# Semaphores cleared a stage later, credits given by TensorE, MoE lists in four passes, and another split of the shared expert's low parts

### What does this kernel compute?

```python
x = x + 0.5 * ffn(layernorm(x))      # 16 experts choose 512 tokens each by sigmoid score; plus a shared expert
x = x + attn(layernorm(x))           # gated linear attention, then MoE
x = x + 0.5 * ffn(layernorm(x))      # the same ffn weights again

def ffn(h):                          # E=16, F=1024, shared F=512
    scores = sigmoid(h @ gate_w.T); topk_score, topk_ids = top_k(scores.T, 512)
    eo = (silu(h[ids] @ gw + gb) * (h[ids] @ up_w + up_b)) @ down_w + down_b
    return scatter_add(eo * topk_score) + shared(h)

def moe(x):                          # E=8, top 2 of 8 per token, capacity 1280 per expert, F=1024
    probs = softmax(x @ router_W + router_b); top 2 per token, normalised
    for e in experts:                # the first 1280 tokens, in order, that chose e
        out[tok] += gate * (gelu(x[tok] @ W1[e] + b1[e]) @ W2[e] + b2[e])
```

### Which lines change?

1. **Clearing.** A scope's end only notes its semaphores in `Scope.left`. `Scope.free_left` clears them all in GpSimd's program of the next stage: behind its first memset in `ffn_front` and in `attention`, behind the gathers for experts 0 and 1 in `run_experts`, and once at the very end. The second meeting of the engines (L78) is gone.
2. **SP's order.** In `attention` the five constant loads stand ahead of `last.wait(sp)`, and all loads of rows behind it. In `ffn_front` of `f2` the load of `masks` moves ahead of `last.wait(sp)`.
3. **Credits.** The eight increments move from the start of VectorE's program to the start of TensorE's.
4. **Low parts.** `act_lo` of steps 0 and 1 is formed by VectorE (that of step 1 ahead of `first_bracket`), of steps 2 to 23 by GpSimd, of 24 to 31 by VectorE.
5. **MoE lists.** Four passes of two experts with 64 lanes and 20 rows. `rows_hot` is one `tensor_tensor` of 20x2x32 elements, `move` four of 320, `lanes_hot` two of 64x32, against a table `number` that GpSimd makes. A product has 40 columns. `place` has 2 instructions for an expert. The gates' arithmetic (L886 to L891) moves ahead of the wait for the prefix sums. The three later passes lie at the steps of `LANES_AT`, `SLOTS_AT`, `PLACE_AT`, `IDS_AT`; GpSimd waits for the second pass's ids in its program for expert 0.

```diff
     def clear(self):
-        if self.sems:
-            self.nc.clear_and_free_semaphores(self.sems)
-            self.nc.all_engine_barrier()
+        Scope.left += self.sems
+    @staticmethod
+    def free_left(nc):
+        if Scope.left:
+            nc.clear_and_free_semaphores(Scope.left)
+            Scope.left = []
...
+        POOL_FROM, POOL_TO = LAG, LISTS + 4
...
-            for n in range(LISTS):
+            for n in range(POOL_FROM, POOL_TO):
                 pool.wait_ge(act_hi_done, n + 1)
...
                 if n == LAG:
+                    activation_low(n - 1)
                     first_bracket()
                     compare()
...
-                if n - 1 >= LISTS and n - 1 < STEPS:
+                if n == 1 or POOL_TO <= n - 1 < STEPS:
                     activation_low(n - 1)
...
-    LANES, RUN = 32, 8
+    LANES, RUN, EG = 64, 8, 2
...
-    def rows_hot(self, dve, g, r0, r1):
-        for r in range(r0, r1):
-            ins = dve.tensor_scalar(self.row_hot[:, r], self.row[:, g], float(r), None, ALU.is_equal)
-        return ins
+    def rows_hot(self, dve, g):
+        shape = [P, self.R, self.EG, T]
+        return dve.tensor_tensor(self.row_hot[:], self.row[:, g].unsqueeze(1).to_broadcast(shape),
+                                 self.number[:, 0:self.R].unsqueeze(2).to_broadcast(shape), ALU.is_equal)
...
-    def lanes_hot(self, dve, g, l0, l1):
-        for i in range(l0, l1):
-            ins = dve.tensor_scalar(self.hot[:, :, i], self.lane[:, g], float(i), None, ALU.is_equal)
-        return ins
+    def lanes_hot(self, dve, g, f):
+        return dve.tensor_tensor(self.hot[:, f], self.lane[:, g, f].unsqueeze(1).to_broadcast([P, self.LANES, T]),
+                                 self.number[:], ALU.is_equal)
...
+        pool.tensor_copy(self.planes.number[:], self.cst[:, C_IOTA:C_IOTA + lanes].unsqueeze(2).to_broadcast([P, lanes, T])
+                         ).then_inc(self.const_done, 1)
...
+        LANES_AT = {(0, 16): (1, 0), (0, 17): (1, 1), (1, 2): (2, 0), (1, 3): (2, 1), (1, 7): (3, 0), (1, 8): (3, 1)}
+        SLOTS_AT = {(0, 19): 1, (1, 5): 2, (1, 10): 3}
+        PLACE_AT, IDS_AT = {(0, 20): 1, (1, 6): 2, (1, 11): 3}, {(0, 22): 1, (1, 9): 2, (1, 14): 3}
...
                 gather_tile(j)
+            Scope.free_left(nc)
...
-                if planes and e == 2:
-                    pool.wait_ge(lists_done, 1)
+                if planes and e in (0, 2):
+                    pool.wait_ge(lists_done, 3 if e else 1)
...
+            pe.sem_inc(raw_lo, RAW0)
+            pe.sem_inc(xt_done, XT0)
+            pe.sem_inc(act_done, ACT0)
+            pe.sem_inc(down_done, DOWN0)
+            pe.sem_inc(raw_hi, RAW0)
+            pe.sem_inc(out_done, OUT0 * NT)
+            pe.sem_inc(landed, 2)
+            pe.sem_inc(read_out, READ0)
...
+            def later_lists(e, st):
+                if (e, st) in LANES_AT:
+                    g, f = LANES_AT[e, st]
+                    planes.lanes_hot(dve, g, f)
+                    if f:
+                        listing.step(planes.rows_hot(dve, g))
+                        planes.move(dve).then_inc(planes_done, 1)
+                if (e, st) in PLACE_AT:
+                    g = PLACE_AT[e, st]
+                    dve.wait_ge(slots_done, g)
+                    planes.place(dve, second_slots, g, gather_ids, range(planes.EG)).then_inc(placed, 1)
+                    dve.wait_ge(placed, g)
```

More of the change, by code:

```diff
@@ L56 @@
 class Scope(ExitStack):
+    left = []
     def __init__(self, nc, tag):
@@ L283, in _ @@
             sp.dma_start(gz, gate_w).then_inc(gz_in, 16)
-            last.wait(sp)
+            if last.asked:
+                sp.dma_start(masks[:], consts[:, C_SAME:C_SAME + 2 * P + T]).then_inc(masks_in, 16)
+                last.wait(sp)
             for g in range(0 if last.asked else 1, G):
                 sp.dma_start(tiles(x_all, g), rows_of(x_in, g)).then_inc(x_in_s[g], 16)
-            sp.dma_start(masks[:], consts[:, C_SAME:C_SAME + 2 * P + T]).then_inc(masks_in, 16)
+            if not last.asked:
+                sp.dma_start(masks[:], consts[:, C_SAME:C_SAME + 2 * P + T]).then_inc(masks_in, 16)
             sp.dma_start(raw[:], shared_w.rearrange("f p w -> p f w")).then_inc(w_in, 16)
@@ L754, in place @@
     def place(self, dve, slots, g, gather_ids, experts):
[L756 to L757 removed]
+        out = gather_ids[:].rearrange("p (g f) j -> p g f j", f=self.EG)[:, g]
+        slots = slots.rearrange("p (j q) f -> p j q f", q=P // self.LANES)
         for f in experts:
[L759 removed]
+            for q in range(P // self.LANES):
                 ins = dve.tensor_scalar(out[q * self.LANES:(q + 1) * self.LANES, f, :],
@@ L864, in vector_planes @@
         dve.tensor_tensor(self.ratio[:], largest[:, 1], largest[:, 0], ALU.subtract).then_inc(self.gate_asked, 1)
+        share = self.share
+        dve.wait_ge(self.gate_ready, 1)
+        own.step(dve.tensor_scalar(share[:, 1], self.ratio[:], 1.0, None, ALU.add))
+        own.step(dve.reciprocal(share[:, 0], share[:, 1]))
+        own.step(dve.tensor_tensor(share[:, 1], share[:, 0], self.ratio[:], ALU.mult))
+        for c, hot_c in enumerate((gate, tie)):
+            own.step(dve.tensor_tensor(hot_c[:], hot_c[:], share[:, c, :].unsqueeze(1).to_broadcast([P, E, T]), ALU.mult))
+        dve.tensor_tensor(self.shown[:].rearrange("p t e -> p e t"), gate[:], tie[:], ALU.add).then_inc(self.gate_shown, 1)
         dve.wait_ge(self.const_done, 1)
@@ L879, in vector_planes @@
         own.step(dve.tensor_copy(planes.lane[:].rearrange("p g f t -> p (g f) t"), self.lane_i[:]))
-        own.step(planes.rows_hot(dve, 0, 0, planes.R))
-        planes.move(dve, 0, planes.R).then_inc(self.moved_done, 1)
-        planes.lanes_hot(dve, 0, 0, planes.LANES).then_inc(self.hot_done, 1)
-        share = self.share
-        dve.wait_ge(self.gate_ready, 1)
-        own.step(dve.tensor_scalar(share[:, 1], self.ratio[:], 1.0, None, ALU.add))
-        own.step(dve.reciprocal(share[:, 0], share[:, 1]))
-        own.step(dve.tensor_tensor(share[:, 1], share[:, 0], self.ratio[:], ALU.mult))
-        for c, hot_c in enumerate((gate, tie)):
-            own.step(dve.tensor_tensor(hot_c[:], hot_c[:], share[:, c, :].unsqueeze(1).to_broadcast([P, E, T]), ALU.mult))
-        dve.tensor_tensor(self.shown[:].rearrange("p t e -> p e t"), gate[:], tie[:], ALU.add).then_inc(self.gate_shown, 1)
+        own.step(planes.rows_hot(dve, 0))
+        planes.move(dve).then_inc(self.moved_done, 1)
+        planes.lanes_hot(dve, 0, 0)
+        planes.lanes_hot(dve, 0, 1).then_inc(self.hot_done, 1)
         dve.tensor_scalar(planes.counts[:], summed[:, :, T - 1], float(MOE_CAP), None, ALU.min)
@@ L1514, in _ @@
                 sp.dma_start(dst, src).then_inc(const_in, 16)
-            for i in range(1, len(LOADS)):
+            last.wait(sp)
+            for i in range(len(LOADS)):
                 load(i)
```

113 lines of the change are left out of this document (49 added, 64 removed).

### Where does the old version spend its time?

How to read it: one execution, slowest core, us unless ns; L and a number is a source line. 1 busy time by engine, 2 the same in 40 slices (tenths; PEclk the granted TensorE clock), 3 DMA queues, 4 the chain that set the end, 5 groups by cost and what they waited for, 6 DMA issues and landing times. The chain is left out here.

```text
span 2370.8 us, 38149 instructions
## 1 busy us (share of the span) xinstructions
PE 2214.9 (93%) x13596; PEld 1931.6 (81%) x13596; DVE 1680.5 (71%) x3681; ACT 902.3 (38%) x1673; POOL 884.7 (37%) x920
## 2 busy tenths in 40 slices
PE   6998999999999699947999999968998999999998
PEld 5887888888889477736889999967887888888887
DVE  5785777777777588865766666645776777777775
ACT  5221333333333477722333333335222333333332
POOL 4201233333322589813524444434201333232332
PEclk9998999999999799968999999989998999999999
DMA  5003455355443411113424444443013445444442
GB/s 181 28 28 115 117 126 135 110 141 127 118 134 79 124 59 41 39 51 83 87 51 85 84 86 86 66 106 103 32 36 119 134 111 145 126 119 129 127 134 45
DMA packets 154108, 228.05 MB, mean 96 GB/s; under 512 B 33344, under 2 KB 104512, under 8 KB 153920
## 3 DMA queue, kind: packets, MB, share of 16 engines
q1 hardware_dynamic: 103664, 158.42, 21.5%
q0 software_dynamic: 39936, 55.93, 13.6%
q10 hardware_dynamic: 10320, 11.27, 1.4%
HBM read 171.16 MB, written 54.39 MB: 95 GB/s over the span
## 5 line engine op out<-in xcount | busy, mean ns | idle before, releaser
L1184 ACT ACTIVATE me_act_f<-me_in,me_bias 128x512 f32<-128x512 f32 (+1 forms) x192 | 119.2, 621 | 298.0 <-PE me_in L142 295.5
L1184 ACT ACTIVATE f2e_silu<-f2e_in,f2e_bias 128x512 f32<-128x512 f32 (+1 forms) x136 | 90.3, 664 | 340.5 <-PE f2e_in L142 293.1
L1184 ACT ACTIVATE f1e_silu<-f1e_in,f1e_bias 128x512 f32<-128x512 f32 (+1 forms) x136 | 90.3, 664 | 339.9 <-PE f1e_in L142 291.7
L140 PE MATMUL f2e_in<-f2e_xt_hi,f2e_w_hi 128*128 128x512 f32 (+1 forms) x544 | 208.5, 383 | 4.0 <-DVE f2e_xt_lo L1252 2.3
L140 PE MATMUL f1e_in<-f1e_xt_hi,f1e_w_hi 128*128 128x512 f32 (+1 forms) x544 | 208.5, 383 | 3.9 <-DVE f1e_xt_lo L1252 2.3
L142 PE MATMUL f1e_in<-f1e_xt_hi,f1e_w_lo 128*128 128x512 f32 (+1 forms) x544 | 207.8, 382 | 0.0
L142 PE MATMUL f2e_in<-f2e_xt_hi,f2e_w_lo 128*128 128x512 f32 (+1 forms) x544 | 207.7, 382 | 0.0
L141 PE MATMUL f1e_in<-f1e_xt_lo,f1e_w_hi 128*128 128x512 f32 (+1 forms) x544 | 207.4, 381 | 0.0
L141 PE MATMUL f2e_in<-f2e_xt_lo,f2e_w_hi 128*128 128x512 f32 (+1 forms) x544 | 207.1, 381 | 0.0
L140 PE MATMUL me_down<-me_w_hi,me_act_hi 128*128 128x256 f32 x640 | 184.0, 288 | 0.0
L141 PE MATMUL me_down<-me_w_lo,me_act_hi 128*128 128x256 f32 x640 | 180.2, 282 | 0.0
(11 more groups left out here) (459 smaller groups left out, 7001.0 us busy)
## 6 DMA issues: line engine op xcount, KB each, us to landing
f_raw<-in_ffn_w SPq DMA_DIRECT2D x256, 384.0 KB, 3.6
m_raw<-in_moe_w SPq DMA_DIRECT2D x64, 256.0 KB, 2.9
f1s_x_all<-in_x SPq DMA_DIRECT2D x8, 512.0 KB, 7.4
after_ffn<-f1s_out SPq DMA_DIRECT2D x8, 512.0 KB, 2.9
after_moe<-ma_x_all SPq DMA_DIRECT2D x32, 128.0 KB, 1.7
m_h<-ma_h SPq DMA_DIRECT2D x32, 128.0 KB, 1.7
f2s_x_all<-after_moe SPq DMA_DIRECT2D x8, 512.0 KB, 7.9
out<-f2s_out SPq DMA_DIRECT2D x8, 512.0 KB, 3.1
```

The costliest lines, as they stand in the source:

```text
L140: pe.matmul(out, lh, rh, start=first, stop=False, skip_group_check=True)
L1184: act.activation(dst[:, st % 2, 0:n], ps_in[st % 2][0][:, 0:n], func, bias=bias[:, b, f:f + 1]).then_inc(silu_done, 1)
```

### What were the times without the change?

| | us |
|---|---|
| median of 3 runs | 2378.57 |
| lowest, highest | 2375.07, 2379.89 |
| profiled execution, own time | 2372.61 |
| its span (first to last instruction) | 2370.8 |
| TensorE busy in the span | 2214.9 (93%) |
| VectorE busy | 1680.5 (71%) |
| mean granted TensorE clock | 0.961 of 2.4 GHz |

### What happened to the run time?

Change in run time: -1.0%.

The changed kernel took 2351.55 us (median; 2348.44 to 2353.55), the kernel before 2376.82 in the same series. The ratio is 0.9895, 95% interval 0.9882 to 0.9909, some 25 us. A second series of the unchanged file gave 0.9907 (0.9890 to 0.9923). I had forecast 2359. The profiled execution took 2348.44, its span is 2346.6, 24.2 shorter than before.

What follows compares the result with a forecast made beforehand. TensorE was busy 93% of the span, so time could come only from its 156 us idle or low clock. Terms summed to −19.2, 2353.4 by the profiled execution, forecast as 2359 for the median; range 2350 to 2370.

Steps and rivals of the forecast that it cites:

- low parts: First steps of f1s and f2s: TensorE's wait for GpSimd's act_lo goes, −3.6 us; steps 20 to 23 count 0.
- later passes: Three narrow list passes replace one: 18.3 us against 15.8, so +2.5, bounds −2 to +8.
- ends of stages: Clearing, second meeting, credits and load order at the stages' ends: −1.6 −2.0 −1.8 −0.3 −1.2, 6.9 us faster.
- first pass: First MoE list pass: fewer VectorE instructions and narrower products, gates ahead cost 1.5; −11.2 us (−7 to −12.5).
- f1s to f1e, f2s to f2e: TensorE saves the 1.0 meeting, issues the credits itself, nets about 0.8 each: −1.6 for both (−1 to −2).
- f1e to ma: Constants go out some 4 us earlier, so rows land quicker: −2.0, bounds 0 and −3.5.
- ma to me: Clear and meeting (1.0) and VectorE's eight credits (0.7) both go from VectorE's path: −1.8.
- me to f2s: Same pattern as at the start of ma, with only one small load moved: −0.3 (0 to −1).
- end: End of the kernel: one clear replaces five drains of three closing scopes, −1.2 (−0.8 to −1.4).
- the rows of `ma` landing before 789.22 − 2: Sign at the start of ma: VectorE has the rows of x more than 2 us before the old 789.22.
- the cheaper passes: Rival, list passes: a 40-column product takes 0.074 and the clock doesn't fall, 9.7 less, 2350; chance 0.12.
- the stage ends that give nothing: Rival: the drain is the landing; without the −2.0, the −0.3 and half the others, −14.6, 2364; chance 0.20.

Runs made afterwards that it cites:

- after: The changed kernel, all five edits against the kernel before: 2351.55 us, ratio 0.9895.
- after_again: The changed kernel, unchanged, run and profiled again in a second series: ratio 0.9907 to the kernel before, 2351.51 us.
- lists_only: Kernel before with the new MoE lists alone (four passes, new form, table number, gates ahead): ratio 0.9941, 14 us faster.
- lists_form: lists_only with two passes of four experts (32 lanes, products of 160 columns) instead of four narrow ones: ratio 1.0030 to the kernel before, 7 us slower.
- ends_only: Kernel before with the clearing, the credits on TensorE and SP's new order alone: ratio 0.9986, 3.3 us faster.
- low_only: Kernel before with the new split of the low parts alone: ratio 0.9960, 9.5 us faster.
- old_order: The changed kernel with SP's old order of loads in attention and ffn_front: ratio 0.9873 to the kernel before.
- held: old_order with ScalarE too waiting for the last scatters before it loads its weights in attention: ratio 0.9887 to the kernel before, 2346.17 us.
- number_act: old_order with the table number made by ScalarE instead of GpSimd: ratio 0.9888 to the kernel before, 2347.31 us.
- warm: number_act with 76 matmuls of unused result on TensorE in the first list pass: ratio 0.9874 to the kernel before, 2343.80 us.
- late_ids: The changed kernel with the second pass's ids made at step 8 of expert 1 instead of step 22 of expert 0: ratio 0.9925 to the kernel before.
- low_two: Kernel before with the low parts of steps 0 and 1 on VectorE and those of steps 20 to 23 left there: ratio 0.9960.
- filler: Kernel before with 12 matmuls of unused result ahead of down(0)'s wait in f1s and f2s: ratio 0.9965, 8.4 us faster.

### Why was the prediction right, by its own steps?

The time was inside the range and the direction right; the gain was 25 instead of 19. That it came so near is in part luck: the terms were wrong by −5 (low parts), −8 (later passes) and −2.5 (two that weren't in the sum) on one side, by +4 (ends of stages), +1 (first pass) and +4 (the end of `ma`) on the other. The terms, forecast and ladder of after (ladder of after_again in brackets):

| term | forecast | measured |
|---|---|---|
| low parts | −3.6 | −8.3 (−8.8) |
| f1s to f1e, f2s to f2e | −1.6 | −0.4 (−0.4) |
| f1e to ma | −2.0 | +0.2 (−0.1) |
| ma to me | −1.8 | −1.8 |
| me to f2s | −0.3 | +0.3 (−0.3) |
| end | −1.2 | −0.9 (−0.9) |
| first list pass | −11.2 | −10.3 (−10.2) |
| later passes | +2.5 | −5.1 (−3.3) |
| end of ma, clock | none | +4.3 (+4.1) |
| behind the first pass, clock | none | −1.5 (−1.5) |
| start of f1s | none | −1.0 (−0.4) |

The rest is 0.3 in `f1e`; the column of after adds to −24.2. The split at the end of `ma` is by rows: the way from TensorE's last product to VectorE's start is 1.8 shorter, and what is left of the step is +4.3.

- **Low parts: the mechanism right, the size wrong.** "Nothing to wait for: −1.75" was the wait alone, and the rows bear it (3.28 less the 1.40 that the count waits more, 1.9). Left out were the clock behind the wait, 1.6 where it stays up, and 0.6 for steps 20 to 23, which I had priced at nothing because TensorE has no wait on `act_lo` there; it has one on `out` (1.32). Both were in the trace of before. By kernels with the old code (mean 0.8 and 0.7 on the ladder; before with 0, lists_only, lists_form, ends_only) against those with the new (−3.8 and −4.0 for after, after_again, low_only, old_order, held, number_act, warm and late_ids), the edit is worth 9.3, beside the 9.5 of low_only by its median runs.
- **First pass: right.** The planes and the rate for `is_equal` came out within 0.1, products 0.8 cheaper (0.085 each, between my bounds). Missed was the price of GpSimd's copy: I called it hidden because nothing waits for its result, and it held VectorE up by 1.5. Without it the forecast would be 0.5 too small. One row was misread: 32 products of 64 columns took 3.75 at the fastest, 0.117 each, and I took 3.5.
- **Later passes: the sign wrong.** The forecast put them at +2.5. Products were 2.3 cheaper in all. The 2.2 for VectorE's tail was a wait of 1.86 in place of 1.32. The 5.1 for the clock is three falls; they came in held and number_act, but after and warm have one and the others two, and the ladder follows the time at half clock in this stretch: 3.4 us in after and warm (−5.1, −6.1), 6.8 in lists_only (−4.3), 10.2 in after_again, old_order, held and number_act (−3.3, −3.5, −2.8, −2.2). (The 15.8 for the old pass isn't the sum of its terms, which is 15.4; with that and the 3.75 my own sum would have been −17.8.) And before itself had drawn badly, with 13.6 us at half clock where the others with its code have 10.2: four kernels with its code there (low_only, low_two, filler, ends_only) have −1.9 on the ladder, which makes a mean of −1.5 with before's 0. The seven kernels with the new lists have a mean of −3.9, so the edit is worth −2.3 and not −5.1.
- **Ends: less than half.** At `ma` to `me` the forecast is right; the rows give 1.8: 2.38 from TensorE's last product to VectorE's start before (1035.23 + 1.02 to 1038.63), 0.56 after (1034.55 + 1.03 to 1036.14). Each kernel with the old end has 2.37 there and each with the new end 0.57.
- **`f1s` to `f1e`: the step failed.** "It saves the 1.0 of the meeting but now issues the credits itself and gains only about 0.8 net" did not happen: from VectorE's last instruction to the first turn it is 2.35 before and 2.38 after, and 2.34 to 2.48 in the kernels with the old end (but for 2.87 in `f2s` of lists_only) against 2.38 to 2.43 in those with the new one, over both stages. The eight increments stand on TensorE 0.15 apart, 1.2 in all ahead of the turn; VectorE made them 0.09 apart, and the turn needed five of them. That eats the meeting. To the first `into` behind it the whole is 6.54 before and 6.31 after, which is the 0.2 of the ladder. TensorE's idle time there (5.08 before, 4.35 after) is no measure of it: it is 5.12 in ends_only and 4.00 in low_only, which has the old end, since TensorE's own clock moves its last product.
- **Start of `ma`: the step failed.** My "quicker landing of the rows" came, 5.2 to 2.0, and was overtaken by the slower landing of the scatters, which a bound of 0 left no room for: the first statistics stand 2.3 later behind the last scatter. The sign "the rows of `ma` landing before 789.22 − 2" is met on the clock of the profile (786.33) and missed once the 5.2 that this kernel is ahead there are taken off. The +0.2 of the ladder flatters the change, since before has two falls of the clock between these marks (3.4 us each, at 809 and 826) and after has none. Like with like, after, after_again and ends_only have +0.2, −0.1 and +0.6 and low_only −1.0, all without a fall; late_ids has +2.4 and the old code 0 to +0.9, all with both. So the new end and the early loads together cost a microsecond or more here.
- **Unforecast: the clock at the end of `ma`.** The half clock began between 1005 and 1029 us in the profiles, with losses of 0 to 4.8, in kernels with the same code in `ma` (low_only 4.8, low_two none). Both profiles of after lost over 4 and those with SP's old order mostly 1 or less. Whether SP's order has a hand in it stays open: the two that have the new order too lost 2.2 (ends_only) and 3.1 (late_ids), so it is 4 of 4 above 2 against 1 of 10; no run showed how it would come about. The times point the same way: the medians of the four kernels with the other edits and SP's old order are 2344.39, 2346.17, 2347.31 and 2343.80, those of after 2351.55 and 2351.51, and of the sixteen executions one is above the lowest of after's eight. Two of the four have a gain of their own (number_act and warm, 1.5 to 2 in the first pass). So edit 2 more likely cost several us in all than gave the 2.0 that I had it down for.

Of the rivals, the cheaper passes came nearest, 2350 (products 0.085, fewer falls of the clock), though a part of its time came from the low parts, which it did not have; the stage ends that give nothing were near the truth at four of the six ends and false at `ma` to `me` and at the last.

The Trainium skill's rule in "TensorE: Matmul & The Clock Gate" (section "Wait — 56ns, not 53.3ns?"), columns divided by the clock, gives by my estimate 0.033 us for 40 columns at 1.2 GHz and 0.017 at 2.4; the same section has a floor of about 0.025 for any small matmul. The rows have 0.085 at both (2.73 in after at a clock of 0.50, 2.70 in warm at 1.00). The measurement decides: the rule doesn't hold for these products, while width still counts (160 columns 0.295). Their moving operand has steps of eight elements between columns; whether that is the reason wasn't tested.

### What carries over to other kernels?

Price a wait of TensorE with the clock behind it: look at the granted clock in the 5 us after it, and at the duration of the same matmul there and elsewhere. "Nobody waits for it" is not the same as free: a GpSimd copy held up VectorE's instruction, an early load made a scatter land late, eight increments moved to TensorE ate the meeting that was saved, and a low part delayed an output two lines further on. Before one term is read from one pair of profiles, compare several kernels with the same code at that place, and count the time at half clock in each; here kernels with the same code differed by 4 to 6 us at the end of `f1s`, at the end of `ma` and in the later passes. Measure a stage's end from what it waits for (VectorE's last instruction) and not by the idle time of the engine that waits.

### What did the runs show of the hardware that I had not expected?

- A VectorE instruction of 256 elements with two tensor inputs took 1.99 us beside a GpSimd copy of 2048 elements, ending 0.27 behind it, and 0.42 beside a ScalarE copy of the same (1.89).
- Twelve matmuls without use in a wait of 3.3 us kept the clock at 1.00 and won 1.6 and 1.3 us.
- Eight semaphore increments in TensorE's program started 0.15 us apart, in VectorE's 0.09.
- Two indirect scatters landed in 3.7 us with the DMA otherwise free and in 8.2 with the stage's early loads beside them (64 to 512 KB apiece), 6.6 with ScalarE's alone.
- f16 products of 40 columns took 0.085 us each at either clock, 160 columns 0.295.
